# Second attention of a four-stage kernel: order of the jobs in the tail of a round, one transposed-x buffer, six probability buffers

## The diff under test

The list of steps of the third layer gets another order. Eight p1 units instead of twelve are interleaved with the score units; the other eight stand one or two at a time between the dense jobs of the tail. The tail was q0, p1, otr, p1, otr, p1, p1, kv, mtr, otr2, xn, fc, q1; it becomes q0, p1, otr, p1, otr, p1, kv, p1, otr2, p1, p1, q1, p1, p1, xn, mtr, fc. As q1 now stands ahead of xn, the transposed x needs one buffer in place of two. The ring of probability buffers grows from five to six.

```diff
--- before.py
+++ after.py
@@ -572,7 +572,7 @@
     HI, LO, PRODS = slice(0, 2 * HD), slice(2 * HD, 3 * HD), 3 * HD
     TOP = PRODS + 2
     ALL = TOP + 2
-    PAIRS_G, UNITS, RING, LAG = GROUPS // 2, 16, 5, 2
+    PAIRS_G, UNITS, RING, LAG = GROUPS // 2, 16, 6, 2
     COLS = 4 * KBLK
     QK = 2 * KT
     QLAND = 2 * 3 * REP * 16
@@ -587,7 +587,7 @@
     ve = sb("w_ve", [P, BT])
     rstd = sb("w_rstd", [P, BT])
     xn = sb("w_xn", [P, BT, DM])
-    xnT = [sb(f"w_xnT{i}", [P, KT, SEQ]) for i in range(2)]
+    xnT = sb("w_xnT", [P, KT, SEQ])
     q_hi, q_lo = (sb("w_q_" + n, [P, PAIRS_G, SEQ], F32R) for n in ("hi", "lo"))
     k_hi, k_lo = (sb("w_k_" + n, [P, BLOCKS, 2, KBLK], F32R) for n in ("hi", "lo"))
     v_tok = [sb(f"w_v_tok{i}", [P, BLOCKS, GROUPS, SLOT]) for i in range(2)]
@@ -632,10 +632,10 @@
         return out
 
     maxima, outs, norm = steps("p1", range(UNITS), 1), steps("otr", range(BT), 0), steps("norm", range(3), 3)
-    order = steps("gather", [0], 3) + merge(units(range(UNITS)) + steps("pv", [UNITS // 2 - 1], 0), maxima[:12]) \
-        + norm[:1] + steps("q", [0], 2) + maxima[12:13] + norm[1:2] + outs[:1] + maxima[13:14] + outs[1:] + norm[2:] \
-        + maxima[14:] + steps("kv", [0], 2) + steps("mtr", [0], 1) + steps("otr2", [0], 0) + steps("xn", [0], 3) \
-        + steps("fc", [0], 0) + steps("q", [1], 2)
+    order = steps("gather", [0], 3) + merge(units(range(UNITS)) + steps("pv", [UNITS // 2 - 1], 0), maxima[:8]) \
+        + norm[:1] + steps("q", [0], 2) + maxima[8:9] + norm[1:2] + outs[:1] + maxima[9:10] + outs[1:] + norm[2:] \
+        + maxima[10:11] + steps("kv", [0], 2) + maxima[11:12] + steps("otr2", [0], 0) + maxima[12:14] + steps("q", [1], 2) \
+        + maxima[14:] + steps("xn", [0], 3) + steps("mtr", [0], 1) + steps("fc", [0], 0)
     jobs = Jobs(SLOTS, ("xn", "q", "kv", "p1", "mtr", "s", "otr", "otr2", "fc"), order, BATCH, work.count[0:SLOTS])
 
     def rounds(eng, step):
@@ -862,7 +862,7 @@
                 if what == "xn":
                     j = ("xn", n)
                     act.wait_ge(full[jobs.slot(j)], jobs.before(b, j) + 1)
-                    nc.scalar.activation(xnT[par][:, :, :].rearrange("p k (t q) -> p t k q", t=BT),
+                    nc.scalar.activation(xnT[:, :, :].rearrange("p k (t q) -> p t k q", t=BT),
                                          banks(*j).rearrange("p t (k q) -> p t k q", k=KT), ACT.Copy).then_inc(done[jobs.slot(j)], 1)
                 if what == "q":
                     j = ("q", n)
@@ -931,7 +931,7 @@
                     free(("q", n), outs=[("xn", 0)])
                     for e in range(2):
                         for k in range(QK):
-                            rhs = ctxT[:, k, :] if k < KT else xnT[par][:, k - KT, :]
+                            rhs = ctxT[:, k, :] if k < KT else xnT[:, k - KT, :]
                             op = nc.tensor.matmul(banks("q", n)[:, 0, e * SEQ:e * SEQ + SEQ], wq[:, k, 2 * n + e, :],
                                                   rhs, start=(k == 0), stop=(k == QK - 1))
                     op.then_inc(full[jobs.slot(("q", n))], 1)
@@ -941,11 +941,11 @@
                     free(("kv", n))
                     for kb in range(BLOCKS):
                         for k in range(KT):
-                            for i, lhs in enumerate((ctxT, xnT[par])):
+                            for i, lhs in enumerate((ctxT, xnT)):
                                 nc.tensor.matmul(banks("kv", n)[i * KBLK:i * KBLK + KBLK, 1, kb * P:kb * P + P],
                                                  lhs[:, k, kb * KBLK:kb * KBLK + KBLK], wv[:, i, k, :],
                                                  start=(k == 0), stop=(k == KT - 1))
-                    for i, rhs in enumerate((ctxT, xnT[par])):
+                    for i, rhs in enumerate((ctxT, xnT)):
                         for k in range(KT):
                             op = nc.tensor.matmul(banks("kv", n)[:, 0, i * SEQ:i * SEQ + SEQ], wk[:, i, k, :], rhs[:, k, :],
                                                   start=(k == 0), stop=(k == KT - 1))
```

## The program it belongs to

```python
# 32 query heads of 16, 8 key/value groups; hidden_states = layernorm(x), ssm_states = ctx
q = _heads(jnp.concatenate([ssm_states, hidden_states], axis=-1) @ Wq, H)
k = _heads(hidden_states @ Wk, HK);   v = _heads(hidden_states @ Wv, HK)
ssm_k = _heads(ssm_states @ Wsk, HK); ssm_v = _heads(ssm_states @ Wsv, HK)
kcat = jnp.concatenate([rep(ssm_k), rep(k)], axis=2)
vcat = jnp.concatenate([rep(ssm_v), rep(v)], axis=2)
scores = q @ kcat.T / sqrt(16) + alibi, masked to the last 64 positions of each half
o = softmax(scores) @ vcat
x = x + tanh(g_xattn[1]) * (o @ Wo)
```

## Where the time went without the edit

| | before |
|---|---|
| time, median of 3 | 1764.81 us (1760.58 to 1772.89) |
| the profiled execution, its time / its span | 1766.38 / 1764.6 us |
| TensorE busy over the span | 1400.6 us, 79% |
| VectorE / ScalarE busy | 863.7 us, 49% / 681.6 us, 39% |
| maxima of the third layer (L827) | 128 times, 1222 ns each, first at 926.5 us, last at 1405.8 us |
| q0 of two successive rounds, start on TensorE | 1008.26 and 1075.23 us |
| 1025.8 to 1066.7 us: TensorE busy, granted clock | 35.88 of 40.90 us, 1.00 |
| 1066.7 to 1084.0 us: TensorE busy, granted clock | 16.98 of 17.30 us, 0.80 |
| 967 to 1400 us: p1 (L968) waited for the copies of the query's low part | 11.3 us in 6 waits |
| 967 to 1400 us: s (L990) waited for the copies of the maxima | 6.0 us in 1 wait |

### One profiled run, no edit

How to read it: one execution, slowest core, us unless ns; L and a number is a source line. 1 busy time by engine, 2 the same in 40 slices (tenths; PEclk the granted TensorE clock), 3 DMA queues, 4 the chain that set the end, 5 groups by cost and what they waited for, 6 DMA issues and landing times. The chain is left out here.

```text
span 1764.6 us, 23090 instructions
## 1 busy us (share of the span) xinstructions
PE 1400.6 (79%) x8945; PEld 918.1 (52%) x8966; DVE 863.7 (49%) x1319; ACT 681.6 (39%) x780; POOL 205.1 (12%) x178
## 2 busy tenths in 40 slices
PE   3488888888644999999467898999899883788975
PEld 3444444543444888888255566556566431333432
DVE  2455556554252344443315444444543514878873
ACT  1054554435312343433000422422331434787783
POOL 0000001000005222320120100100100001212200
PEclk8699999998855999999777999999999896889887
DMA  6332334421314544551362332342233104000000
GB/s 174 97 83 63 67 76 82 83 46 51 124 48 150 172 146 163 179 186 67 127 140 38 78 73 43 69 75 53 58 54 52 20 1 150 0 25 12 12 24 24
DMA packets 103309, 140.48 MB, mean 80 GB/s; under 512 B 63029, under 2 KB 67941, under 8 KB 99385
## 3 DMA queue, kind: packets, MB, share of 16 engines
q1 hardware_dynamic: 96938, 120.34, 26.3%
q0 software_dynamic: 5760, 18.88, 3.7%
q10 hardware_dynamic: 528, 0.09, 0.0%
HBM read 80.32 MB, written 23.07 MB: 59 GB/s over the span
## 5 line engine op out<-in xcount | busy, mean ns | idle before, releaser
L827 DVE TENSOR_REDUCE w_neg_max<-ps 128x4 f32<-128x1024 f32 x128 | 155.1, 1222 | 106.6 <-PE ps L973 106.4
L375 DVE TENSOR_REDUCE c_neg_max<-ps 128x4 f32<-128x1024 f32 x128 | 155.4, 1223 | 50.6 <-PE ps L509 50.0
L896 ACT ACTIVATE w_probs<-ps 128x1024 f32<-128x1024 f32 (+1 forms) x128 | 112.6, 919 | 87.9 <-PE ps L994 85.5
L447 ACT ACTIVATE c_probs<-ps 128x1024 f32<-128x1024 f32 x128 | 124.7, 1035 | 39.1 <-PE ps L527 39.0
L968 PE MATMUL ps<-w_kT,w_qT 50*128 50x256 f32 x512 | 71.7, 364 | 49.3 <-DVE w_neg_max L827 18.9
L509 PE MATMUL ps<-c_kT,c_qT 48*128 48x256 f32 x512 | 63.7, 338 | 54.9 <-DVE c_neg_max L375 39.1
L509 PEld LDWEIGHTS ps<-c_kT,c_qT 48*128 48x128 f32 x512 | 41.6, 201 | 106.1 <-DVE c_neg_max L375 52.4
L968 PEld LDWEIGHTS ps<-w_kT,w_qT 50*128 50x128 f32 x512 | 45.3, 208 | 81.4 <-issue 35.9
L873 ACT ACTIVATE w_q_hi<-ps 128x512 fp32r<-128x512 f32 x16 | 9.6, 598 | 179.9 <-PE ps L935 179.9
L1939 PE MATMUL ps<-f_w,f_xqT 128*128 128x512 bf16 x246 | 75.8, 460 | 1.5 <-issue 1.2
L538 PE MATMUL ps<-c_probs,c_v_tok 128*32 128x512 f32 x512 | 73.9, 652 | 2.3 <-ACT c_probs L447 2.3
(11 more groups left out here) (285 smaller groups left out, 2855.4 us busy)
## 6 DMA issues: line engine op xcount, KB each, us to landing
m_wgu<-in_m_wgu SPq DMA_DIRECT2D x8, 1408.0 KB, 6.1
y_d<-m_y SPq DMA_DIRECT2D x8, 1280.0 KB, 6.3
c_qT<-c_q_hi SPq DMA_DIRECT2D x64, 128.0 KB, 4.6
c_w_raw<-in_f_w SPq DMA_DIRECT2D x8, 1024.0 KB, 6.8
m_w_raw<-in_f_w SPq DMA_DIRECT2D x8, 1024.0 KB, 6.8
w_qT<-w_q_hi SPq DMA_DIRECT2D x256, 32.0 KB, 2.1
m_wd<-in_m_wd SPq DMA_DIRECT2D x8, 768.0 KB, 6.7
c_ctxT<-in_ctxT SPq DMA_DIRECT2D x8, 512.0 KB, 3.8
```

Source lines behind the costliest of these rows:

```text
L375: nc.vector.tensor_reduce(neg_max[:, t, :, 2 * ip:2 * ip + 2, gi], banks(*j).rearrange("p r (i k) -> p r i k", i=2), AX.X, ALU.max, negate ...
L447: nc.scalar.activation(probs[:, n % RING, :, :], banks(*j), ACT.Exp).then_inc(done[jobs.slot(j)], 1)
L827: nc.vector.tensor_reduce(neg_max[:, :, a, gi, qb:qb + 2], banks(*j)[:, :, 0:2 * COLS].rearrange("p r (e k) -> p r e k", e=2), AX.X, ALU.m ...
L896: nc.scalar.activation(probs[:, n % RING, :, 0:cols], banks(*j)[:, :, 0:cols], ACT.Exp).then_inc(done[jobs.slot(j)], 1)
```

## Expected

TensorE was taken to bound the third layer. Net about +9 us in six full rounds (54 us) plus 6 us in the round before gave 1765 + 60 = 1825 us; the forecast was 1824 us, range 1790 to 1850.

## Timing with the edit

The edit cost 4.8% of the run time.

The changed kernel takes 1850.17 us (1842.98 to 1854.77), the kernel before 1762.69 us in the same comparison: ratio 1.0485, 95% interval 1.0457 to 1.0513. It is slower by 4.9%. The profiled execution has a span of 1848.6 us, 84.0 more than before.

A forecast was written before the change was run, and what follows sets the result against it.

The forecast's parts named there:

- The change adds no work, only waits can move: Third layer, rounds of 67 us: TensorE is seldom idle, its work stays the same, so only its waits can move the time.
- SyncE issues its copies one after the other, 0.64 us each: SyncE's queue: 24 copies issue in 15.5 us; the four maxima copies, formerly ahead of the second query half's 24, now stand behind.
- The score unit can start 22.9 us after the second query half: Next row's first score unit: 19.7 us until the last query copy lands, plus 3.2 us for context load and maxima copies.
- An idle stretch of 12 us a round: TensorE ahead of the next row's first score unit: about 11 us of work within 22.9 us, so idle for 12 us.
- A gain of 3 us a round elsewhere: TensorE's older waits: 2.03 us for query copies, 0.94 us before x transposes, about 0.4 us for a PSUM slot may go.
- A lower clock, left to the range: After the idle stretch the granted clock may fall, as 0.80 was read behind the 2.03 us wait; covered by the range.
- 6 us more in the round ahead of the first row: The round before the six full ones has no output projection to hide behind and now waits 6.0 us; 6 us added.
- 9 us more in the sixth full round: Net about +9 us was forecast in each of six full rounds, 54 us in all; this is the sixth.
- The sum: Whole kernel: 54 us from six full rounds and 6 us from the round before them, 1765 + 60 = 1825 us.
- The way to the other side, copies that land in time: SyncE issues faster when more is queued, leaving only the 3 us gain in six or seven rounds: about 1745 us.

## Afterwards

### Why the prediction was right in its direction and low in its size

The main cause of the 4.9% is the order of the copies on SyncE's queue. With the second query half ahead of the transposes of the maxima in the list, its 24 copies, 15.4 us of issue, and a context load are issued ahead of the four copies that the next row's first score unit needs. TensorE stood idle for 11.85 to 14.53 us ahead of that unit in each of the five full rounds. With those four copies put first on SyncE, and every other engine's order left as changed, the kernel took 1753.2 us instead of 1850.2. With the four copies put last on SyncE alone in the kernel before, it took 1906.7 us instead of 1770.3.

Point by point:

- **The change adds no work, only waits can move.** Right for the work: 2414 recorded matmuls in five rounds before and after. But their busy time rose from 293.6 to 300.8 us, so waits were not all that moved.
- **SyncE issues its copies one after the other, 0.64 us each.** Right: 24 copies took from 1058.92 to 1074.35 us, and the four copies of the maxima went out at 1075.03, behind the 24 and the context load, 13.5 us after the transposes of the maxima had begun. The Trainium skill, "DMA: Bandwidth & Descriptors", section "Anatomy of one DMA — SWDGE (gpsimd) path", says that a semaphore wait is held on the issuing sequencer, not in the DMA engines. The trace agrees: SyncE's queue issued nothing from 1056.48 until 1058.92 us, and VectorE finished the low part of the query half, for which the 24 wait, at 1058.89.
- **The score unit can start 22.9 us after the second query half.** Low by 2 to 3 us: that half gave way to the next matmuls at 1057.46 and the unit started at 1082.37, 24.9 us later; in the next round it was 25.9. The term that was too small is the landing. The forecast let the last copy land 1.7 us after its issue, as in the kernel before; here TensorE started 4.9 us after the last of the four copies had been issued. The 24 themselves went out in 15.4 us, about 1 us less than the 16.6 that the forecast took from the kernel before. With the context load issued behind the four copies instead, the mean wait of five rounds fell from 13.0 to 11.3 us. Gathers that GpSimd issued from 1073.11 to 1077.90 us, beside these copies, went with slow landings too: 4.3 to 5.3 us with the load and the gathers, 2.9 to 3.3 with the load alone, 2.1 to 2.2 with neither.
- **An idle stretch of 12 us a round.** The mean of the five was 13.0 us. In the first of them the projection that covers the copies ran slowly, 8.7 us in place of 7.1, and hid part of the longer way; there the wait was the shortest, 11.85 us.
- **A gain of 3 us a round elsewhere.** Near: idle time grew by 10.3 us a round (51.5 / 5) under a wait of 13.0, so 2.7 us went away. The wait for the query's low part, 1.4 to 2.3 us, is gone, and the one of 0.94 us ahead of the x transposes is 0.40.
- **A lower clock, left to the range.** This term was missing in the sum. Behind the wait the matmuls of the score phase are slow for some 4 us. From 1152 to 1164 us, the later part of the wait and those matmuls, the granted clock was 0.50, or 1.2 GHz; from 1165 to 1175 it was 1.00. This is TensorE's timeline after, first at the lower clock, then at the full one:

```profile
1160.41 0.99 PE L990 MATMUL ps<-w_qT,w_kT 52*128 52x512 f32 x2
1161.20 0.65 PE L994 MATMUL ps<-w_mask_k,w_sel 64*128 64x512 bf16 x2
...
1165.67 0.59 PE L990 MATMUL ps<-w_qT,w_kT 52*128 52x512 f32 x2
1166.10 0.39 PE L994 MATMUL ps<-w_mask_k,w_sel 64*128 64x512 bf16 x2
```

  The busy time shows it as 7.2 us in five rounds, 1.4 us each. With the maxima first on SyncE, the same 2414 matmuls took 291.4 us at a granted clock of 1.00. A round thus grew by 10.3 + 1.4 = 11.7 us where 9 had been forecast.
- **6 us more in the round ahead of the first row.** Too small, and given without a working. The wait there went from 6.00 to 18.06 us, and from the first transposed x to the first of the five rounds the kernel took 137.0 us instead of 125.8, 11.2 more. The forecast's own 22.9 us, less the 4.4 us that TensorE took for its jobs between the query half and the score unit there, would have given a wait of 18.5 us.
- **9 us more in the sixth full round.** Too large. From the sixth round to the last output projection of the layer the kernel took 127.6 us instead of 120.9, 6.7 more. The wait there was 8.29 us; neither the context load nor the gathers stood near the four copies, which landed in 2.1 to 2.2 us.
- **The sum.** 11.2 + 58.7 + 6.7 = 76.6 us lie in the changed layer, where 60 were forecast. Another 7.4 us of the 84.0 between the two profiled executions lie ahead of it: the first transposed x was evicted at 889.9 us instead of 882.5. No code changed there, and in the four other kernels it came at 879.7 to 883.5 us. The delay arose in the first layer, whose last weight load of a maxima unit (L509) began at 424.7 us instead of 417.1; why that execution was late is open. The median of 1850.17 us stood just beyond the upper end of the range, 1850, and 26 us above the time forecast.
- **The way to the other side, copies that land in time.** It did not happen: the issue of the 24 ran at the same pace with more queued behind them. Once they were out of the way a gain did show, 2.2 us a round where 3 were forecast: with the maxima first on SyncE a round took 62.7 us (313.5 / 5) against 64.9, the whole kernel 0.9898 of before (interval 0.9872 to 0.9923). The 1745 us named for that case was 8 us too low.

The move of four more maxima units into the tail was not at fault. Alone, with the second query half left behind the output projection, it took 1757.5 us, 0.9924 of before (interval 0.9893 to 0.9954).

### What to carry to other kernels

When jobs are moved in one shared list of steps, follow it through every engine that walks the list, the DMA-issuing one above all: here four short copies that TensorE waited for went behind 24 whose first reader, maxima unit 8, stood in the tail of the next round. Add up issue times per queue between the producer and the consumer and compare them with the matmuls that cover them. The lists need not be the same: one order for TensorE and another for SyncE gave the gain of the move without its loss.

### What the runs showed of the hardware

Two things that the sum had not counted. Small copies within SBUF landed later when other transfers had been issued just ahead of them. With a 0.5 MB load just ahead instead of behind, the median landing of the copies of the maxima was 3.5 us instead of 2.2. The Trainium skill, "DMA: Bandwidth & Descriptors", section "Queues, rings and completion order", says that each DMA engine consumes the descriptors of a ring in order; the two runs agree with that, though they don't show which engines the copies ran on. A load is not the only thing that slow landings go with: in the kernel before, the four copies issued from 1036.89 us, directly behind six copies of 128 KB each and with no load near, took 3.1 to 4.2 us.

And a wait costs more than its length: with 13 us of idle time in each round the granted clock over five rounds, idle time included, fell from 0.98 to 0.91 and the same matmuls took 2.4% longer (300.75 against 293.56 us). Against the kernel with the maxima first on SyncE, the same order without these waits, it was 300.75 against 291.40 us. The price did not grow with the wait: with the four copies put last in the kernel before, the waits were 21.7 to 23.1 us in five rounds, and the matmuls took 298.5 us against 293.56 without them.
